# Half of the Mamba preparation is moved into the scan loop, and ScalarE makes every second input term in its first quarter

### What does this kernel compute?

```python
proj = x @ W_in.T
xs, z = jnp.split(proj, 2, axis=-1)
xp = jnp.pad(xs, ((0, 0), (d_conv - 1, 0), (0, 0)))
conv = conv_b
for k in range(d_conv):
    conv = conv + xp[:, k:k + l, :] * conv_w[:, k]
u = silu(conv)
x_dbl = u @ W_x.T
dt_r = x_dbl[..., :dt_rank]
Bm = x_dbl[..., dt_rank:dt_rank + d_state]
Cm = x_dbl[..., dt_rank + d_state:]
dt = jax.nn.softplus(dt_r @ W_dt.T + b_dt)
A = -jnp.exp(A_log)
dA = jnp.exp(dt[..., None] * A)
dBu = dt[..., None] * Bm[:, :, None, :] * u[..., None]

def step(h, inp):
    dA_t, dBu_t, C_t = inp
    h = dA_t * h + dBu_t
    y = jnp.einsum('bds,bs->bd', h, C_t)
    return (h, y)
...
y = jnp.moveaxis(ys, 0, 1) + u * D
y = y * silu(z)
return y @ W_out.T
```

### Which lines change?

The preparation is cut in halves of two batches. Only the first half is made ahead of the loop; the rank, B and C, step and gate projections of the second half, and its turned copies, are made on TensorE beside the loop's steps, each through PSUM bank 7 at a step fixed in a table, and ScalarE copies each out one step later. The x half of the input projection stays ahead of the loop for all batches. The last tap of the convolution with its bias is now made by ScalarE from PSUM. The Silu of u's second half, and the Silus of the gate, are made in the loop on ScalarE. In the first quarter ScalarE makes the input term of every second step, not of two in three. B and C are split in bf16 parts by halves, the second at step 11. The loads of x and of the TTT weights are issued later, the second half of B and C goes out at step 24. At the end of the kernel, the eight loads of the experts' rows signal two semaphores, so that the adds wait for four tiles at once.

The core of the diff; long runs of lines that are only removed are left out, as they stand in the kernel above.

```diff
-DT_BANKS = (4, 6, 0, 4)
+DT_BANKS = (2, 3, 0, 2)
+Z_BANKS = (4, 5, 3, 1)
...
 def on_act(it):
-    return it % 3 != 0
+    return it % 2 == 1 if it < NS else it % 3 != 0
...
+BESIDE = {(0, 6): ("rank",), (0, 8): ("bc",), (0, 10): ("ut", 1, 0), (0, 12): ("ut", 1, 1), (0, 14): ("bt", 1),
+          (1, 0): ("dt", 4), (1, 2): ("dt", 5), (1, 4): ("dt", 6), (1, 6): ("dt", 7), (1, 8): ("z", 4),
+          (1, 10): ("ut", 2, 0), (1, 12): ("ut", 2, 1), (1, 14): ("z", 5), (2, 0): ("z", 6), (2, 2): ("z", 7),
+          (2, 10): ("ut", 3, 0), (2, 12): ("ut", 3, 1)}
+PLACE = {what: n for n, what in enumerate([("bt", 0), ("ut", 0, 0), ("ut", 0, 1)] + list(BESIDE.values()))}
...
-        YS = view((wa_start, NBLK * T)).rearrange("p (m t) -> p m t", m=NBLK)
+        DTUT = view((wa_start, 2 * T)).rearrange("p (i t d) -> p i t d", i=2, t=4)
+        DA = view((wa_start + 2 * T, 2 * T)).rearrange("p (i t) -> p i t", i=2)
         ZS = view(wa.take(NBLK * T)).rearrange("p (m t) -> p m t", m=NBLK)
         U = view(wa.take(NBLK * T)).rearrange("p (m t) -> p m t", m=NBLK)
+        YS = U
...
-        TB = [view(at).rearrange("p (t d) -> p t d", t=4) for at in (loop.take(T), DTR_)]
-        DA = view((c_start, 2 * T)).rearrange("p (i t) -> p i t", i=2)
-        DTUT = view(XT_).rearrange("p (i t d) -> p i t d", i=2, t=4)
+        TB = [view(loop.take(T)).rearrange("p (t d) -> p t d", t=4) for _ in range(2)]
         BT = view((wb_start + 10 * T, NT * 2 * NS)).rearrange("p (t n) -> p t n", t=NT)
-        SPZ = view((wa_start, NBLK * T)).rearrange("p (m t) -> p m t", m=NBLK)
+        SPZ = [view((at, T)).rearrange("p (m t) -> p m t", m=2)
+               for at in (X_[0], X_[0] + T, TTTW_[0], TTTW_[0] + T)]
...
-        yy_in = [sem(f"yy_in{n}") for n in range(NT)]
+        yy_in = [sem(f"yy_in{n}") for n in range(2)]
...
-            sp.dma_start(bc_rows, BCF[0:2 * NS, :]).then_inc(S["bc_out"], 16)
+            sp.dma_start(bc_rows[:, 0:HALF], BCF[0:2 * NS, 0:HALF]).then_inc(S["bc_out"], 16)
             sp.wait_ge(S["bc_out"], 16)
             for it in range(STEPS):
+                if it == 24:
+                    sp.wait_ge(S["side_copied"], PLACE["bc",] + 1)
+                    sp.dma_start(bc_rows[:, HALF:], BCF[0:2 * NS, HALF:]).then_inc(S["bc_out"], 16)
+                    sp.wait_ge(S["dt_ready"], 2)
+                    sp.dma_start(arena[:, X_[0]:X_[0] + X_[1]], dram["x"]).then_inc(ld["x"], 16)
+                    sp.wait_ge(S["bc_out"], 32)
...
+            sp.wait_ge(S["dt_ready"], 4)
+            sp.dma_start(ttt_all, dram["ttt"]).then_inc(ld["ttt"], 16)
...
+                def project_x(n, m):
                     for k in range(KD):
-                        mm = pe.matmul(bank(g % 8), w_inT[:, k, m * P:(m + 1) * P], XT[:, k, n * 512:(n + 1) * 512],
+                        mm = pe.matmul(bank(4 * n + m), w_inT[:, k, m * P:(m + 1) * P], XT[:, k, n * HALF:(n + 1) * HALF],
                                        start=(k == 0), stop=(k == KD - 1))
                     mm.then_inc(S["proj_ps"], 1)
+                def project_u(b, lo, width, n, m):
+                    return pe.matmul(psum[0:width, b, :], w_xT[:, m, lo:lo + width], U[:, m, n * HALF:(n + 1) * HALF],
+                                     start=(m == 0), stop=(m == NBLK - 1))
+                def project_dt(b, n, m):
+                    return pe.matmul(bank(b), mb["w_dtT"][:, m * P:(m + 1) * P], DTR[:, n * HALF:(n + 1) * HALF],
+                                     start=True, stop=True)
+                def project_z(b, n, m):
+                    for k in range(KD):
+                        mm = pe.matmul(bank(b), w_inT[:, k, DI + m * P:DI + (m + 1) * P], XT[:, k, n * HALF:(n + 1) * HALF],
+                                       start=(k == 0), stop=(k == KD - 1))
+                    return mm
+                def rank(m):
+                    pe.wait_ge(S["u_ready"], m + 1)
+                    return project_u(0, 0, RANK, 0, m)
+                pe.wait_ge(ld["in"], 32)
+                for m in range(NBLK):
+                    project_x(0, m)
+                pe.wait_ge(ld["in_x1"], 16)
+                project_x(1, 0)
                 pe.wait_ge(ld["mamba"], 16)
...
+                pe.wait_ge(S["xs_copied"], 4)
+                rank(0)
+                rank(1)
+                project_x(1, 1)
+                rank(2)
+                rank(3).then_inc(S["dbl_ps"], 1)
+                project_u(1, RANK, 2 * NS, 0, 0)
                 pe.wait_ge(S["dtr_copied"], 1)
...
+                for m in range(2):
+                    project_dt(DT_BANKS[m], 0, m).then_inc(S["dt_ps"], 1)
+                project_x(1, 2)
+                for m in range(1, NBLK):
+                    mm = project_u(1, RANK, 2 * NS, 0, m)
+                mm.then_inc(S["dbl_ps"], 1)
+                project_x(1, 3)
+                project_dt(DT_BANKS[2], 0, 2).then_inc(S["dt_ps"], 1)
                 pe.wait_ge(S["spz_ready"], 1)
-                project_dt(3)
-                pe.wait_ge(S["spz_ready"], NBLK)
+                project_dt(DT_BANKS[3], 0, 3).then_inc(S["dt_ps"], 1)
+                pe.wait_ge(ld["in_z"], 16)
+                pe.wait_ge(S["xs_copied"], 6)
+                pe.wait_ge(S["spz_ready"], 2)
+                pe.wait_ge(S["bc_ready"], 2)
+                for m in range(NBLK):
+                    project_z(Z_BANKS[m], 0, m).then_inc(S["z_ps"], 1)
...
+                def beside(what):
+                    pe.wait_ge(S["side_copied"], PLACE[what])
+                    if what[0] == "bt":
+                        if what[1] == 0:
+                            pe.wait_ge(S["bc_copied"], 1)
+                        for t in range(4):
+                            at = what[1] * HALF + t * P
+                            mm = pe.transpose(psum[:, 7, t * 2 * NS:(t + 1) * 2 * NS], BCF[0:2 * NS, at:at + P],
+                                              ident[0:2 * NS, 0:2 * NS])
+                    elif what[0] == "ut":
+                        k, r = what[1:]
+                        n, q = k // 2, k % 2
+                        pe.wait_ge(S["dt_ready"], k + 1)
+                        for t in range(2):
+                            for j in range(2):
+                                at = n * HALF + (2 * r + t) * P
+                                mm = pe.transpose(psum[:, 7, (2 * t + j) * P:(2 * t + j + 1) * P],
+                                                  DTU[:, 2 * q + j, at:at + P], ident)
+                    elif what[0] == "rank":
+                        pe.wait_ge(S["u_ready"], NBLK + 1)
+                        for m in range(NBLK):
+                            mm = project_u(7, 0, RANK, 1, m)
+                    elif what[0] == "bc":
+                        for m in range(NBLK):
+                            mm = project_u(7, RANK, 2 * NS, 1, m)
+                    elif what[0] == "dt":
+                        mm = project_dt(7, 1, what[1] - NBLK)
+                    else:
+                        mm = project_z(7, 1, what[1] - NBLK)
+                    mm.then_inc(S["side_ps"], 1)
                 pe.wait_ge(ld["ident"], 16)
...
+                pe.wait_ge(S["xs_copied"], 8)
                 spread_b(0)
-                turn_dtu(0, 0)
-                turn_dtu(0, 1)
+                beside(("bt", 0))
+                beside(("ut", 0, 0))
+                beside(("ut", 0, 1))
+                pe.wait_ge(S["spz_ready"], 4)
+                pe.wait_ge(S["z_copied"], NBLK)
                 for it in range(STEPS):
-                    k, st = it // NS, it % NS
+                    at = divmod(it, NS)
                     if it + 1 < STEPS and not on_act(it + 1):
                         spread_b(it + 1)
                     if on_act(it):
                         turn_term(it)
-                    if st in (8, 9) and k + 1 < 4:
-                        turn_dtu(k + 1, st - 8)
+                    if at in BESIDE:
+                        beside(BESIDE[at])
...
+                def take_x(n, m):
+                    g = 4 * n + m
                     act.wait_ge(S["proj_ps"], g + 1)
+                    if g == 0:
+                        act.wait_ge(ld["mamba"], 16)
+                    act.activation(U[:, m, n * HALF:(n + 1) * HALF], bank(g), ACT.Identity,
+                                   scale=conv_w[:, m, DCONV - 1:DCONV], bias=mb["conv_b"][:, m:m + 1])
                     act.activation(XS[:, m, 2 * n:2 * n + 2, DCONV - 1:], bank(g).rearrange("p (b t) -> p b t", b=2),
                                    ACT.Copy).then_inc(S["xs_copied"], 1)
...
                 def inner(m):
                     act.wait_ge(S["conv_done"], m + 1)
-                    act.activation(U[:, m, :], U[:, m, :], ACT.Silu).then_inc(S["u_ready"], 1)
+                    act.activation(U[:, m, 0:HALF], U[:, m, 0:HALF], ACT.Silu).then_inc(S["u_ready"], 1)
+                take_x(0, 0)
+                take_x(0, 1)
+                take_x(0, 2)
                 inner(0)
```

(167 more changed lines are left out.)

44 lines of the change are left out of this document (3 added, 41 removed).

### What does the profiler show before the change?

One profiled execution on the slowest core, in us unless ns is written; L12 is line 12 of the kernel. 1 busy time (PEld: TensorE's weight loads), 2 busy tenths in 40 slices (PEclk: granted clock), 3 DMA queues, 4 the chain that ended last, 5 costly groups with the idle time before them and its releaser, 6 DMA issues.

```text
span 1243.7 us, 13940 instructions
## 1 busy us (share of the span) xinstructions
PE 1040.7 (84%) x4166; PEld 640.2 (51%) x4166; DVE 791.6 (64%) x1823; ACT 614.2 (49%) x1580; POOL 437.4 (35%) x673
## 2 busy tenths in 40 slices
PE   8868696897788899876999899889998999898790
PEld 3334353454444347552565646565665656674680
DVE  6369999885788213788476756665665766525235
ACT  4496787871454320324666456555665466511340
POOL 0037585873034400023324243425132431135351
PEclk9969898989887999887999999999998999989895
DMA  6112222220890000100000000000000000003973
GB/s 243 38 42 70 66 86 65 89 83 9 324 279 15 1 1 1 31 1 1 1 1 1 1 0 1 1 1 1 1 1 1 1 1 1 1 1 127 289 246 101
DMA packets 36569, 69.05 MB, mean 56 GB/s; under 512 B 3688, under 2 KB 21100, under 8 KB 35728
## 3 DMA queue, kind: packets, MB, share of 16 engines
q1 hardware_dynamic: 34240, 63.96, 16.2%
q0 software_dynamic: 2256, 4.21, 0.9%
HBM read 58.69 MB, written 17.72 MB: 61 GB/s over the span
## 4 chain that ended last, share of the span: by engine, by line
PE 32%; DVE 20%; ACT 10%; POOL 7%; issue 6%; DMA 4%; SPq 0%; POOLq 0%; DVEq 0%; ACTq 0%
PE psum L684 5%; PE psum L794 4%; PE psum L893 4%; PE psum L870 4%; DMA rows_to<-arena 3%; PE psum L828 3%; DVE arena L1720 3%; PE psum L818 2%; ACT arena L1280 2%; PE psum L692 2%; ACT arena L1137 2%; DVE arena L1731 2%; PE psum L883 2%; DVE arena L1560 2%; POOL rows_of L2063 1%
## 5 line engine op out<-in xcount | busy, mean ns | idle before, releaser
L1985 POOL TENSOR_TENSOR arena<-arena 128x1024 f32<-128x1024 f32 x64 | 151.3, 2374 | 139.4 <-DVE arena L1521 134.0
L1720 DVE TENSOR_REDUCE arena<-psum 128x1 f32<-128x512 f32 x128 | 87.9, 686 | 96.6 <-PE psum L870 53.4
L2027 POOL TENSOR_TENSOR arena<-arena 128x512 f32<-128x512 f32 x48 | 52.8, 1099 | 261.7 <-DVE arena L1699 261.4
L549 PE MATMUL psum<-arena 128*128 128x512 f32 x256 | 129.1, 640 | 12.6 <-POOL arena L1985 6.6
L893 PE MATMUL psum<-arena 128*128 128x256 f32 x512 | 123.9, 384 | 5.6 <-ACT arena L1295 5.6
L870 PE MATMUL psum<-arena 128*128 128x512 f32 x256 | 123.0, 606 | 2.7 <-ACT arena L1254 2.7
L893 PEld LDWEIGHTS psum<-arena 128*128 128x128 f32 x512 | 97.6, 192 | 46.1 <-issue 27.3
L1521 DVE TENSOR_TENSOR_SCAN arena<-arena,psum 128x1024 f32<-128x1024 f32 x42 | 95.5, 2277 | 21.3 <-PE psum L577 9.3
L1295 ACT ACTIVATE arena<-psum 128x512 f32<-128x512 f32 x128 | 73.4, 596 | 58.1 <-PE psum L883 57.3
L1280 ACT ACTIVATE arena<-psum,arena 128x512 f32<-128x512 f32 x128 | 98.5, 781 | 5.6 <-DVE arena L1722 5.6
L883 PE MATMUL psum<-arena 128*128 128x128 f32 x512 | 76.4, 280 | 26.7 <-DVE arena L1731 23.7
(11 more groups left out here) (267 smaller groups left out, 2084.0 us busy)
## 6 DMA issues: line engine op xcount, KB each, us to landing
arena<-bc_rows SPq DMA_DIRECT2D x64, 256.0 KB, 3.2
arena<-experts_of SPq DMA_DIRECT2D x31, 384.0 KB, 4.1
experts_of<-in_moe SPq DMA_DIRECT2D x3, 2048.0 KB, 25.2
arena<-in_attn SPq DMA_DIRECT2D x1, 5408.0 KB, 23.7
rows_of<-arena SPq DMA_DIRECT2D x1, 3983.5 KB, 41.4
arena<-in_ffn SPq DMA_DIRECT2D x1, 3136.0 KB, 10.3
arena<-in_in SPq DMA_DIRECT2D x4, 512.0 KB, 5.1
arena<-in_ctx SPq DMA_DIRECT2D x1, 2048.0 KB, 14.7
```

What stands on the lines that cost most here:

```text
L549: mm = pe.matmul(bank(4 + j), ident, HC[:, it % 3, j * HALF:(j + 1) * HALF], start=(st == 0), stop=(st == NS - 1))
L1720: step(dve.tensor_reduce(nmax[:, g % 4:g % 4 + 1], bank(2 * (h % 2) + m), AX.X, ALU.max, negate=True))
L1985: pool.tensor_tensor(HC[:, it % 3, :].rearrange("p (m t) -> p m t", m=2), H[:, it % 2, :].rearrange("p (m t) -> p m t", m=2), CB[:, it % 4 ...
```

### How long did it take before?

| what | value |
|---|---|
| median of 3 runs | 1247.54 us |
| profiled execution's own time | 1245.48 us |
| its span in the profile | 1243.7 us |
| PE, DVE, ACT, POOL busy | 1040.7, 791.6, 614.2, 437.4 us |
| PE in the window 150 to 250 us (inside the loop) | 77.61 us busy of 100 |
| PE in the loop by line: sums L549, turns L577, B L557, turned dt*u L567 | 129.1, 50.0, 9.1, 6.4 us: 194.6 of the 225 us loop |
| first and last scan of the loop start at | 66.07 and 287.05 us |
| one table load of ScalarE | 1.28 us |
| one group of four scaled copies on ScalarE (L1100) | 1.69 us |

### Did it help?

Slower: a run takes 0.98% more time than it did.

The changed kernel takes 1259.32 us, the median of 7 runs (1257.42 to 1262.88); the kernel before took 1246.29 us beside it (7 runs, 1245.88 to 1252.83). The ratio is 1.0098, 95% interval 1.0077 to 1.0118: slower by 1%, where 1243 us was forecast. The profiled execution took 1258.10 us, its span is 1256.0 us against 1243.7.

What follows compares the result with a forecast made beforehand. Bounds: a preparation until VectorE's first scan at 66.07 us, then a 64-step loop with VectorE busiest. 1247.5 - 19 + 14 + 2.5, about 1245, less a little for shorter ScalarE work, gave 1243 us, range 1232 to 1251.

Steps and rivals of the forecast that it cites:

- Gain ahead of the first scan: Preparation: 18 us less TensorE work and slightly less VectorE work, first scan at 46 to 47 us, 19 us earlier.
- I take 4 us of delay: Loop: the 18 us of TensorE work moved there cost 4 us, mostly while sitting between turned terms and sums.
- the 87%: Loop: TensorE's busy share before the change, read from the table, where the 18 us of work move in.
- The strongest way to slower: First three quarters: TensorE becomes the limit, its 18 us return with VectorE's 5 us and the tail, 1254 us; slower 0.14.
- Added VectorE work: Loop: two more input terms at 1.2 us each and six half-width operations splitting B and C (3 us), 5 us.
- Silus on ScalarE: Loop: ScalarE's block behind step 2 grows 5.5 us, 3 us reaching VectorE; the same Silu in the third quarter costs 2 us.
- The end of the kernel: Final adds: waiting for four tiles at once puts the adds of tiles 0 and 1 later, 2.5 us lost.
- The sum: Whole kernel: 19 us gained, 14 us back in the loop, 2.5 us lost at the end; 1243 us forecast.

### Why was the prediction wrong?

- **The main cause.** The changed kernel is 13 us slower because TensorE, which takes its work in program order, is stopped in the loop by the new projection jobs. All share one PSUM bank, and each waits until ScalarE has copied the one before it out. ScalarE did that copy last in its step: behind a decay that itself waits for VectorE's scan, and once behind a softplus. The overdue sums and the turned terms behind the job then arrive late, and VectorE stands. With ScalarE's copy moved to the front of its step and nothing else changed, the kernel took 1247.18 us (ratio to the kernel before 1.0003) in place of 1259.32 (ratio 1.0098), and the loop 235.64 us in place of 248.09.
- **Gain ahead of the first scan, right in its kind.** Forecast 19 us from 18 us less TensorE work ahead of it; TensorE was busy for 16.2 us less ahead of the first scan (53.53 to 37.37), which came 16.96 us earlier (66.07 to 49.11 us).
- **The step that failed: "I take 4 us of delay" for the TensorE work in the loop.** It was sized from TensorE's busy share, as an amount that either fits in or does not. The share was misread too: the 87% add up lines whose matmuls overlap in the trace, and TensorE was busy in 176.74 of the 225 us, 79%. What was missed is the chain through the bank: job, copy on ScalarE, next job. Where 4 us were forecast, VectorE's waits for TensorE rose by 16.8 us: 15.6 for turned terms (9.3 to 24.9) and 1.2 for a sum. With half of the moved matmuls left out and all waits kept, the loop was only 2.5 us shorter; with the copies early and all matmuls kept, the waits for turned terms were 8.9 us. The strongest way to slower was named as TensorE becoming the limit, at 1254 us: right in the engine, wrong in the mechanism, as TensorE was busy for only 193.94 us of the changed loop's 248.09, and for as long (193.40) in the 235.64 us loop with the copies early. The Trainium skill, PSUM — Partial Sum Buffer, section "Engine vs sequencer instructions", says that the queues of ScalarE, VectorE and GpSimd are strictly first in, first out, and that matmuls start and complete in program order. The trace agrees: the turned term of step 23 had been scaled by 143.97 us and its transposes began at 153.98, behind a job that waited 6.80 us.
- **Added VectorE work, nearly right.** Forecast 5 us; VectorE's busy time in the loop rose by 5.3. The added parts were two input terms at 1.20 us and 4.05 us for splitting B and C, whose first operation took 1.83 us there against 0.41 ahead of the loop.
- **Silus on ScalarE, right in size for the operations, in part for the wait.** Forecast 3 us in the first quarter and 2 in the third; the wait ahead of scan 4 went from 3.98 to 6.05 us, by 2.1, and the third quarter grew by 3.4 us, with a wait of 3.99 us for ScalarE ahead of scan 38. There the softplus had also moved from behind step 2 to behind step 4, and no run tells the two apart. The three Silus took 1.92, 1.90 and 1.92 us. By the Trainium skill, ScalarE: Activation LUTs, section "What ACT_TABLE_LOAD costs", an activation with immediate scale and bias takes 186 ns and 0.833 ns for each element, an estimate of 1.89 us for 2048 elements; the trace agrees with 1.90 to 1.92.
- **Not seen: where the softplus of the third quarter's tokens went.** It moved from behind step 2 of the second quarter, where VectorE is busy gating for 3.6 us, to behind step 5, where VectorE is only waiting for the next decay. With this put back, and the projections that it needs made one job earlier, the second quarter took 62.01 us in place of 66.90. The first quarter was 2.3 us longer there, and the kernel's 1257.15 us cannot be told from the changed one's.
- **Not seen: the new split costs.** With ScalarE making two terms of three again in the first quarter the kernel took 1252.55 us (ratio 1.0040, 1.0010 to 1.0071). The new split was taken as 2.4 us of VectorE work and a relief for ScalarE; it also makes step 9 depend on a turned term right behind the B and C job. So part of its cost is that of the late copies, and what it costs with the copies early was not measured.
- **The end of the kernel, right.** Forecast 2.5 us from waiting for four tiles at once; the stretch from the last expert's output to the last normalisation grew by 2.7 us, and by 2.3 us with the grouped waits alone in the kernel before.
- **The sum, and luck in it.** The loop was to give back 14 us (4 + 5 + 3 + 2) and gave 27.1. With the copies early it gave 14.7, but that this is near the forecast is luck: VectorE's waits for TensorE rose by only 0.7 us there (9.3 to 8.9 for turned terms, and 1.1 for a sum), and its waits for ScalarE's decays by 11.0 (5.1 to 16.1) where 5 were forecast. Even then the kernel was level with the one before, not faster: its last scan was 3.6 us earlier, and 5.0 us were lost behind the loop, 2.7 at the end and 2.3 in between. The cause of these 2.3 us stays open; the granted clock was 0.98 in one stretch of 200 us there (596 to 796 us) where it was 1.00 before.

### What carries over to other kernels?

Work put "beside" a loop on an engine that takes its queue in order is not filler: each piece is a place where the whole queue can stop. Before asking whether the busy share has room, write down for each piece what it waits for, where that stands in the other engine's order, and what stands behind the piece; here moving ScalarE's copies to the front of their steps was worth 12 us, while leaving out half of the moved matmuls was worth 2.5 us in the loop. A long block on a helper engine costs least under a block of the engine that sets the time, so when its inputs come later, look at what it will now stand under; here that was worth 4.9 us of one quarter of the loop, though not of the kernel's time.

### What did the runs show of the hardware?

A stopped TensorE can pay twice. Behind its wait of 6.80 us in the changed kernel the clock was granted at half, the 1.2 GHz level, and the step projection took 2.08 us in place of 1.02 (136.81 us, same shape, clock 1.00). The windows of that wait and of what followed (columns: length, busy us and instructions of PE, PEld, DVE, ACT, POOL, granted clock, DMA share, GB/s):

```profile
141.00:149.00 8.00, 1.30 (x9) 0.86 (x8) 4.94 (x3) 7.94 (x12) 4.30 (x2) 0.83 0.74 237
149.00:151.00 2.00, 1.90 (x3) 0.88 (x4) 0.00 (x0) 1.97 (x4) 0.00 (x0) 0.50 0.01 3
151.00:154.00 3.00, 3.00 (x7) 1.24 (x6) 0.00 (x0) 3.00 (x7) 0.00 (x0) 0.65 0.01 3
```

It does not happen at every wait of the same length: the B and C job stood 2.83 us in the changed kernel and in the one with the softplus moved, and took 3.62 us in the first and 5.32 us in the second.
